# Front of a transformer block with cross-attention: fewer unread identity products, context LayerNorm by pairs of tiles, the order of the wv products

### Which function is being tuned?

```python
def _ln(x):
    mu = jnp.mean(x, axis=-1, keepdims=True)
    var = jnp.var(x, axis=-1, keepdims=True)
    return (x - mu) * jax.lax.rsqrt(var + LN_EPS)
# x (16, 100, 512), context (16, 722, 512), c (16, 512); NH = 16 heads of 32
c_proj = jax.nn.silu(c) @ W_mod + b_mod
shift_a, scale_a, gate_a, shift_m, scale_m, gate_m = jnp.split(c_proj, 6, axis=-1)
qkv = (_ln(x) * (1 + scale_a[:, None]) + shift_a[:, None]) @ W_qkv + b_qkv
q, k, v = jnp.split(qkv, 3, axis=-1)
attn_w = jax.nn.softmax(jnp.einsum('bhqd,bhkd->bhqk', q, k) * scale, axis=-1)
attn_out = jnp.einsum('bhqk,bhkd->bhqd', attn_w, v)
x = x + gate_a[:, None] * (attn_out @ W_proj + b_proj)
q_c = _ln(x) @ W_qc + b_qc
kv_c = _ln(context) @ W_kvc + b_kvc          # the front works on this: wv is the V half of W_kvc
k_c, v_c = jnp.split(kv_c, 2, axis=-1)
c_attn_w = jax.nn.softmax(jnp.einsum('bhqd,bhsd->bhqs', q_c, k_c) * scale, axis=-1)
x = x + jnp.einsum('bhqs,bhsd->bhqd', c_attn_w, v_c) @ W_cproj + b_cproj
h = jax.nn.gelu((_ln(x) * (1 + scale_m[:, None]) + shift_m[:, None]) @ W_mlp1 + b_mlp1)
x = x + gate_m[:, None] * (h @ W_mlp2 + b_mlp2)
```

### Which lines change?

Five things change, all in the first 62 us. The first run of identity products has 11 instead of 18. The context LayerNorm of batch entry 0 is done in three chains of two tiles, no longer a chain of two and one of four. The first half of the wv split moves from GpSimd to VectorE, and both halves stand ahead of the second chain; the cast itself stays on ScalarE. The high products of tiles 0 and 1 go by halves of wv, both tiles with the first half, then both with the second. And transposes, V products and the modulation products (mod) stand in another order, with mod 2 between the two sv products and mod 3 ahead of the last query/key product; the rotation of PSUM banks follows that order.

```diff
--- before.py
+++ after.py
@@ -49,11 +49,11 @@
     _at += _n
 BIAS_COLS = _at
 
-POOL_SPLITS = [("v", 0), ("k", 0), ("k", 1)] + [(c, half) for c in range(1, MC, 2) for half in range(2)]
+POOL_SPLITS = [("k", 0), ("k", 1)] + [(c, half) for c in range(1, MC, 2) for half in range(2)]
 LATE_LOW = ["v"] + list(range(MC))
 LEAD = 7
 EARLY_TILES = 2
-CTX_CHAINS = (slice(0, EARLY_TILES), slice(EARLY_TILES, CT), slice(0, CT))
+CTX_CHAINS = (slice(0, EARLY_TILES), slice(EARLY_TILES, 2 * EARLY_TILES), slice(2 * EARLY_TILES, CT), slice(0, CT))
 UNITS = B * FC
 SELF_UNITS = 2 * FC
 HEADS = UNITS * HPF
@@ -85,24 +85,25 @@
     s += [("load_ctx0", t) for t in range(EARLY_TILES + 1, CT)]
     load("mod0", "x", "mod1", "q", "sk", "sv", "k", "mod2", "xt", "ctx1", "mod3", "proj", "qc")
 
-    s.append(("prewarm", 18))
+    s.append(("prewarm", 11))
     s += [("ctx_st", 0, t) for t in range(EARLY_TILES)] + [("ctx_chain", 0)] + [("ctx_norm", 0, t) for t in range(EARLY_TILES)]
     s.append(("ctx_st", 0, EARLY_TILES))
     s += [("T", 0, t) for t in range(EARLY_TILES)] + [("prewarm", 6)]
     high("v")
-    s += [("ctx_st", 0, t) for t in range(EARLY_TILES + 1, CT)] + [("split", "v", 0)]
-    s += [("Vhigh", 0, t) for t in range(EARLY_TILES)] + [("Vlow", 0, t, 0) for t in range(EARLY_TILES)]
-    s += [("ctx_chain", 1)] + [("ctx_norm", 0, t) for t in (2, 3)] + [("split", "v", 1), ("T", 0, 2), ("T", 0, 3), ("mod", 0)]
+    s += [("split", "v", 0), ("ctx_st", 0, 3), ("split", "v", 1)]
+    s += [("Vhigh", 0, t, half) for half in range(2) for t in range(EARLY_TILES)] + [("Vlow", 0, t, 0) for t in range(EARLY_TILES)]
+    s += [("ctx_chain", 1)] + [("ctx_norm", 0, t) for t in (2, 3)]
     for t in range(EARLY_TILES):
         s += [("Vlow", 0, t, 1), ("V", 0, t)]
-    s += [("ctx_norm", 0, 4), ("ctx_norm", 0, 5)]
+    s += [("T", 0, 2), ("T", 0, 3), ("mod", 0)]
+    s += [("ctx_st", 0, 4), ("ctx_st", 0, 5), ("ctx_chain", 2), ("ctx_norm", 0, 4), ("ctx_norm", 0, 5)]
     v = [values(0, t) for t in range(CT)]
-    s += v[2][:1] + [("T", 0, 4)] + v[2][1:] + [("modturn", 0), ("mod", 1)] + v[3][:1] + [("T", 0, 5), ("x_ln",)] + v[3][1:]
-    s += [("modturn", 1)] + v[4] + [("xturn", 0), ("xturn", 1)] + v[5]
-    s += [("qk", 0), ("qk", 1), ("qk", 2), ("qk", 3), ("sv", 0), ("sv", 1), ("mod", 2), ("modturn", 2)]
+    s += v[2] + [("modturn", 0)] + v[3][:3] + [("T", 0, 4)] + v[3][3:] + [("T", 0, 5), ("mod", 1), ("x_ln",)]
+    s += v[4] + [("modturn", 1)] + v[5][:2] + [("xturn", 0), ("xturn", 1)] + v[5][2:]
+    s += [("qk", 0), ("qk", 1), ("qk", 2), ("qk", 3), ("sv", 0), ("mod", 2), ("sv", 1), ("modturn", 2)]
     split("k")
     s += [("scores", 0), ("qk", 4), ("ctx_st", 1, 0), ("scores", 1), ("ctx_st", 1, 1), ("qk", 5), ("ctx_st", 1, 2),
-          ("qk", 6), ("ctx_st", 1, 3), ("qk", 7), ("ctx_st", 1, 4), ("ctx_st", 1, 5), ("mod", 3), ("modturn", 3)]
+          ("qk", 6), ("ctx_st", 1, 3), ("mod", 3), ("qk", 7), ("ctx_st", 1, 4), ("ctx_st", 1, 5), ("modturn", 3)]
     for u in range(SELF_UNITS):
         s.append(("pt", u))
         if u + 2 < SELF_UNITS:
@@ -206,9 +207,9 @@
     NTH[_s] = _count[_kind]
 NTH_ROUND = {s: i + 1 for i, s in enumerate(x for x in PLAN if x[0] == "split")}
 
-PIECES = [("V",) + s[1:] if s[0] == "Vhigh" else s for s in PLAN
+PIECES = [("V",) + s[1:3] if s[0] == "Vhigh" else s for s in PLAN
           if s[0] in ("T", "K", "V", "Vhigh", "mod", "modturn", "xturn", "aturn", "xback")
-          and not (s[0] == "V" and s[1] == 0 and s[2] < EARLY_TILES)]
+          and not (s[0] == "Vhigh" and s[3] > 0) and not (s[0] == "V" and s[1] == 0 and s[2] < EARLY_TILES)]
 PIECE_BANKS = {"start": (0, 1, 6, 7, 2, 3), "self": (6, 7), "turn": (4, 6, 7), "norm": (5, 6, 7, 2, 3, 6),
                "gap": (6, 7), "cross": (7,), "late": (0, 1), "tail": (7, 6)}
 
@@ -574,15 +575,16 @@
                 for _ in range(n):
                     pe.matmul(bank[:, 5, 0:P], ident[:], ident[:], start=True, stop=True)
             elif kind == "Vhigh":
-                bt, t = arg
+                bt, t, half = arg
                 at_t, n = TILES[t]
                 piece = ("V", bt, t)
                 out = bank[0:n, BANK_OF[piece], :]
-                freed(BEFORE[piece])
-                pe.wait_ge(sm["t_lo"], CT * bt + t + 1)
-                for k in range(FC):
-                    if t == 0 and k % 2 == 0:
-                        pe.wait_ge(sm["w_hi"], NTH_ROUND[("split", "v", k // 2)])
+                if half == 0:
+                    freed(BEFORE[piece])
+                    pe.wait_ge(sm["t_lo"], CT * bt + t + 1)
+                if t == 0:
+                    pe.wait_ge(sm["w_hi"], NTH_ROUND[("split", "v", half)])
+                for k in range(half * FC // 2, (half + 1) * FC // 2):
                     pe.matmul(out, c_hi[:, k, at_t:at_t + n], w("v", "hi")[:, k, :], start=(k == 0), stop=False)
                     pe.matmul(out, c_lo[:, k, at_t:at_t + n], w("v", "hi")[:, k, :], start=False, stop=False)
             elif kind == "Vlow":
@@ -1111,13 +1113,13 @@
 
             tiles = CTX_CHAINS[chain]
             if part == 0:
-                dve.wait_ge(sm["mv_c"], CT + CT if chain == 2 else tiles.stop)
+                dve.wait_ge(sm["mv_c"], CT + CT if chain == B + 1 else tiles.stop)
             rsqrt_part(dve, sm["rstd_c_done"], RSQRT_STEPS * chain, part, mean_var_c[:, tiles], var_eps_c[:, tiles],
                        half_bits_c[:, tiles], rstd_c[:, tiles], work_c[:, tiles])
 
         def ctx_normalise(bt, t):
             n = TILES[t][1]
-            chain = 2 if bt == 1 else 0 if t < EARLY_TILES else 1
+            chain = B + 1 if bt == 1 else t // EARLY_TILES
             dve.wait_ge(sm["rstd_c_done"], RSQRT_STEPS * (chain + 1))
             dve.tensor_scalar(c_raw[bt][0:n, t, :], c_raw[bt][0:n, t, :], mean_var_c[0:n, t, 0:1], rstd_c[0:n, t:t + 1],
                               ALU.subtract, ALU.mult).then_inc(sm["ctx_normed"], 1)
@@ -1161,7 +1163,7 @@
             elif kind == "ctx_st":
                 ctx_statistics(*arg)
             elif kind == "ctx_rs":
-                ctx_rsqrt(2, arg[1])
+                ctx_rsqrt(B + 1, arg[1])
             elif kind == "ctx_norm":
                 ctx_normalise(*arg)
             elif kind == "split":
```

### Where does the old version spend its time?

One profiled execution on the slowest core, in us unless ns is written; L12 is line 12 of the kernel. 1 busy time (PEld: TensorE's weight loads), 2 busy tenths in 40 slices (PEclk: granted clock), 3 DMA queues, 4 the chain that ended last, 5 costly groups with the idle time before them and its releaser, 6 DMA issues.

```text
span 247.4 us, 5587 instructions; the slowest of 8 cores (245.6 to 247.4 us)
## 1 busy us (share of the span) xinstructions
PE 231.2 (93%) x2178; PEld 207.0 (84%) x2178; DVE 153.7 (62%) x375; ACT 108.8 (44%) x236; POOL 60.9 (25%) x62
## 2 busy tenths in 40 slices
PE   2998999999999999999989999999999978999992
PEld 2976769378999999799978999898988668999991
DVE  2687360167576465733296887776578677787744
ACT  2044243064434443132216555445464765687631
POOL 0030000057000000100003453344362009646501
PEclk9999999999999999999999999999999999999998
DMA  6999999930046646503703564992990499000002
GB/s 153 257 281 342 344 323 325 338 136 3 3 112 149 125 89 152 127 19 105 182 0 94 134 149 95 286 246 81 333 318 20 117 305 339 9 3 0 0 3 66
DMA packets 13775, 38.10 MB, mean 154 GB/s; under 512 B 2838, under 2 KB 5014, under 8 KB 12062
## 3 DMA queue, kind: packets, MB, share of 16 engines
q1 hardware_dynamic: 13318, 37.64, 52.7%
q10 hardware_dynamic: 432, 0.11, 0.2%
HBM read 26.95 MB, written 0.41 MB: 111 GB/s over the span
## 4 chain that ended last, share of the span: by engine, by line
PE 83%; DVE 7%; DMA 5%; ACT 2%; issue 1%; SPq 1%; DVEq 0%
PE bank L287 11%; PE bank L790 7%; PE bank L910 5%; PE bank L620 5%; PE bank L294 5%; DMA c_raw<-in_ctx_dram 5%; PE bank L606 4%; PE bank L765 4%; PE bank L621 4%; PE bank L608 4%; PE bank L622 4%; PE bank L607 4%; PE bank L819 4%; PE bank L635 2%; PE bank L911 2%; PE bank L721 2%
## 5 line engine op out<-in xcount | busy, mean ns | idle before, releaser
L1400 POOL TENSOR_TENSOR sums<-probs 128x300 f32<-128x300 f32 x28 | 23.5, 839 | 59.0 <-ACT probs L1028 59.0
L1269 DVE TENSOR_REDUCE neg_top<-bank 100x1 f32<-100x724 f32 x32 | 28.7, 908 | 10.7 <-PE bank L765 10.7
L1028 ACT ACTIVATE probs<-bank 128x300 f32<-128x300 f32 x64 | 23.4, 418 | 22.8 <-PE bank L790 20.4
L790 PEld LDWEIGHTS bank<-q_stack,k_stack 104*128 104x128 f32 x192 | 24.3, 185 | 1.4 <-issue 1.1
L790 PE MATMUL bank<-q_stack,k_stack 104*128 104x100 f32 x192 | 24.7, 265 | 0.0
L1377 POOL TENSOR_TENSOR mlp_lo<-mlp_raw,mlp_hi 128x512 fp32r<-128x512 f32 x16 | 21.2, 1346 | 9.3 <-ACT mlp_hi L932 9.3
L620 PE MATMUL bank<-c_hi,wk_hi 128*128 128x362 f32 (+1 forms) x64 | 23.0, 360 | 0.4 <-DVE k_lo L1186 0.4
L621 PE MATMUL bank<-c_lo,wk_hi 128*128 128x362 f32 (+1 forms) x64 | 21.0, 329 | 0.0
L622 PE MATMUL bank<-c_hi,wk_lo 128*128 128x362 f32 (+1 forms) x64 | 21.0, 327 | 0.0
L910 PE MATMUL bank<-h_parts,mlp_hi 128*128 128x400 f32 x64 | 20.1, 367 | 0.6 <-DVE h_parts L1331 0.6
L294 PE MATMUL bank<-m_parts,mlp_hi 128*128 128x400 f32 x60 | 18.6, 364 | 0.0
(11 more groups left out here) (176 smaller groups left out, 510.3 us busy)
## 6 DMA issues: line engine op xcount, KB each, us to landing
mlp_raw<-in_w_mlp_dram SPq DMA_DIRECT2D x16, 512.0 KB, 9.5
mod_raw<-in_w_chunks_dram SPq DMA_DIRECT2D x6, 1024.0 KB, 15.5
k_stack<-k_hi SPq DMA_DIRECT2D x48, 90.2 KB, 2.1
c_raw<-in_ctx_dram SPq DMA_DIRECT2D x10, 256.0 KB, 5.7
k_stack<-k_lo SPq DMA_DIRECT2D x24, 90.2 KB, 2.1
k_stack<-k_hi_late SPq DMA_DIRECT2D x16, 90.2 KB, 4.0
wv_raw<-in_w_chunks_dram SPq DMA_DIRECT2D x2, 512.0 KB, 10.0
wq_raw<-in_w_chunks_dram SPq DMA_DIRECT2D x1, 1024.0 KB, 19.0
```

The costliest lines, as they stand in the source:

```text
L790: mm = pe.matmul(bank[0:n, TS_BANK + t // 3, (t % 3) * N:(t % 3 + 1) * N], k_stack[:, head, at_t:at_t + n], q_stack[:, head % HPF, head // ...
L1269: dve.tensor_reduce(neg_top[:, h:h + 1], bank[0:N, M_BANKS[h % 2]:M_BANKS[h % 2] + 2, 0:HALF], AX.XY, ALU.max, negate=True).then_inc(sm["n ...
```

### How fast was the old version?

| | |
|---|---|
| time, median of 3 | 249.58 us (249.41 to 249.75) |
| the profiled execution's own time | 249.59 us |
| its span, slowest core (all cores) | 247.4 us (245.6 to 247.4) |
| TensorE busy | 231.2 us, 93% |
| VectorE, ScalarE, GpSimd busy | 153.7, 108.8, 60.9 us |
| chain that ended last | TensorE 83%, VectorE 7%, DMA 5% |
| granted TensorE clock, core shown | 0.996 |

### What happened to the run time?

The edit saved 0.79% of the run time.

The changed kernel takes 247.46 us (median of 9 runs, 247.10 to 248.37) against 249.52 us for the kernel before (10 runs) on the same chip: ratio 0.9921, 95% interval 0.9910 to 0.9932. It is faster, by 2.06 us.

What follows compares the result with a forecast made beforehand. TensorE was taken to bound the front, running almost without a break from 14.11 us to the end. Terms 1.5 + 0.5 + 0.2 = 2.2 us, perhaps 0.1 us lost, gave 247.5 us, 8 times in 10 within 246.6 to 248.9.

Steps and rivals of the forecast that it cites:

- The identity products: Ahead of the V products: 7 fewer free about 1.7 us, and the V products start near 12.7 us, 1.4 us earlier.
- The next limit: VectorE's normalisation of context tiles 2 and 3: first tile at about 19.0 us, not 19.4, with 16.7 us of products behind.
- The first query product: End of the V products on TensorE: query products start near 36.0 us, 1.5 us earlier.
- The wait for x: Ahead of the query products: a short wait, included in their start near 36.0 us; no size of its own.
- the second mod place: Second 0.5 us wait for mod_row: half returns as a wait for the last query/key copy, leaving 0.2 us gain.
- the term of 0.7 us: TensorE's two 0.5 us waits for mod_row: 0.5 us gained at the first, 0.2 us at the second.
- the order by halves: V products on TensorE: taking wv by halves hides the cast of its second half; no size given.
- The danger named: Gap of about 0.8 us ahead of V products lowers the clock: +3.8 us, 251.2 us; chance of slower 0.06.
- Passing it on: Behind the front: dense TensorE passes the 2.2 us on to the end, with perhaps 0.1 us lost.

### Why was the prediction right, and where a step of it missed?

The forecast was 247.5 us (range 246.6 to 248.9), faster; measured 247.46 us. The total is right, but partly because misses offset each other.

**The main cause** is that two limits stood almost on top of each other in the front, and the change lowered both. TensorE was held up by identity products that nobody reads, and close behind that by VectorE's LayerNorm chain over four tiles. With only the identity products cut from 18 to 11 the kernel took 249.78 us against 249.91 (ratio 0.9997): TensorE then waited up to 1.29 us for the normalised tile. With everything changed but the identity products it took 249.23 us against 249.91 (0.9968). With everything changed but the chain by pairs it took 250.11 us against 249.91 (1.0015). With everything changed it took 247.46 us against 249.52 (0.9921). With the cut, the chain by pairs and the later transposes alone it took 248.37 us against 249.69 (0.9960). So the cut pays only once tile 2 no longer waits for the chain over four tiles, and these two, with the later transposes that go with the pairs, carry most of the gain; the pairs by themselves weren't run. What the pairs bring went to another place than tile 2, though: without the rest they start its normalisation at 16.59 us on the mean core, against 18.04 before, and with the two splits of wv ahead of the chain it starts at 17.94.

**The identity products.** The forecast was that seven fewer free 1.7 us and bring the first V product forward by 1.4 us. Measured on the mean of the cores, counted from the first identity product, it was 0.8 us (8.95 to 8.15), and 0.8 to 1.1 us in the six kernels that had the cut. The term was sized too large for two reasons. The transposes behind the shorter run came while passes were still slow, 1.68 us for eight on one core in place of 1.04. And on two cores where the identity matrix landed early, TensorE waited 1.3 to 1.5 us for the cast of wv, whose data had only landed then. The Trainium skill, "TensorE: Matmul & The Clock Gate", Part 1, says that the engine begins at 1.2 GHz and reaches 2.4 GHz after sustained work; the passes agree, 0.23 us at first and 0.125 us later, though the granted clock in the profile reads 1.00 over that stretch, so that the lower level is read from the durations alone.

**The next limit.** The forecast put the first transposes of tile 2 at 19.0 us and 16.7 us of products behind it. Measured: 18.3 to 18.9 us over the cores, and 16.74 us behind it, against 18.06 before. This step held, with both engines at that point: six of the eight cores didn't wait for the normalised tile, two waited 0.20 and 0.26 us. On the mean core the transposes of tile 2 didn't move at all (18.64 to 18.62 us); what was gained is that 0.9 us of low products and a 0.32 us wait for a bank no longer stand behind that point.

**The first query product** was forecast at 36.0 us, 1.5 us earlier. In the profiled executions the last core reached it at 35.66 us against 37.55, and the mean core at 35.36 against 36.70. The wait for x that was counted in, about 0.3 us, was on no core. So on the slowest core this term measured 1.9 us, not 1.5, and that hid what the mod places lacked; as 1.34 us on the mean core shows, the figure hangs on which core and which execution is read. The eight cores reached this point within 1.74 us of each other before and 0.63 after, but with the cut and the pairs alone within 1.63, and over all executions the slowest core lay 0.79 us above the mean one both before (29 executions) and after (10). So the spread is not what the change gained, and the mean core gained about 2.0 us too (an estimate from those spans); where the half microsecond lies that the profiled executions don't show is open.

**The step that failed: the second mod place.** The forecast was 0.5 us for the first of the two waits for mod_row and 0.2 us for the second, as half of that one was to come back as a wait for the last query/key copy. The first gave 0.48 us (8.53 to 8.05 us for that piece of TensorE's timeline). The second gave nothing and cost 0.16 us (8.81 to 8.97 us from the turn of mod 2 to the first transposes of the probabilities): TensorE waited 0.49 us for mod_row before, and 0.50 us for the last query/key copy after. With both places put back alone the kernel took 248.16 us against 249.91 (0.9933), and the stretch from query to key grew by 0.32 us. A further 0.09 us went in front of the first place. So the term of 0.7 us measured 0.23 us (23.72 to 23.49) to 0.32 us.

**The wv split and the order by halves.** The forecast gave the order by halves a part, hiding the second cast. With the cut, the chain by pairs and the later transposes alone, without the order by halves, without the split on VectorE and with the low products in their old place, the front took 30.50 us from the first identity to the first query product, against 30.71 us in the changed kernel and 32.09 before. The time of that kernel was 248.37 us against 249.69 (ratio 0.9960, 0.9940 to 0.9981), so it gained less than this by time. In three of its eight executions the slowest core had a mean granted clock of 0.991 to 0.993, which no core had in the executions of the changed kernel; the other five have a median of 248.02 us, 0.9933. With one half of the split back on GpSimd the ratio was 0.9946 (0.9929 to 0.9962), with no loss in the trace. So the mean core of the profiled executions gets nothing from these parts. That they keep the slowest core out of such falls of the clock would fit, and is neither shown nor excluded.

**The danger named** was a fall of the clock in a longer gap. In the changed kernel the gap ahead of the V products reached 1.47 us on one core, and its products still ran at 0.235 us, with a granted clock of 1.00. With the single chain the gaps ahead of tile 2 were longer: behind 1.84 and 1.96 us, in which TensorE did nothing, the granted clock between 20 and 24 us was 0.69 and 0.73, a mix of the two levels, and 32 passes took 1.94 us in place of 1.08. It cost one core 1.35 us, where the forecast had 3.8, and six of the twelve executions of that kernel had a core at a mean clock of 0.992 or less. So the danger was real; in the traces it struck in front of tile 2 and not in front of the V products, and in none of the ten executions of the changed kernel.

**Passing it on.** From the first key product to the end a core needed 186.08 us before and 186.21 after, so the gain reached the end. The 0.13 us are core 0 alone, which was among the first at the query products (35.07 us) and ended last: it waited 0.6 us for x_tok in the self-attention; its chain of waits leads back to transfers into k_stack; the other seven needed 186.11.

### What carries over to other kernels?

- Where two engines reach a point almost together, lowering one of them may measure as nothing, and that zero doesn't say that the part is useless: the same cut of identity products gave 0.1 us in the kernel before, within the noise, and 1.2 us with the chain over four tiles split and the order changed.
- For a kernel whose time is that of the slowest of several cores, read the same point on every core, and the spans of many executions before a difference between cores is put down to the change. Here one pair of profiled executions showed the cores closer together, and the average over ten and more did not.
- A wait that is to be filled by moving work costs the wait that the work used to cover: look what stood behind the moved piece before counting the gain.

### What did the runs show of the hardware?

- Two splits that overlap on VectorE and GpSimd, each reading two tensors in SBUF, didn't share: VectorE's took up to 2.58 us instead of 1.19, and on all eight cores it ended 1.07 to 1.09 us after GpSimd's, whenever it had started (taking 1.28 to 2.58 us), while GpSimd's stayed at 2.4 us. The Trainium skill, "SBUF — State Buffer", section "Who interferes with whom", says that a VectorE instruction with two SBUF inputs contends with a GpSimd one that reads SBUF, and that the port pair which they share is an exclusive lock; the trace agrees.
- The first identity passes took 0.23 us each against 0.125 us later while the granted clock column read 1.00; a fall later in the run did show there, as 0.73. The column alone doesn't tell the rate of the first microseconds.
